# ScalarE writes the masks of two attention stages and the bias of queries and keys into PSUM, and TensorE's products are added onto them

**Profile.** The page is one execution under the profiler, slowest core; times in us unless marked ns, Lnnn a source line. Parts: engine busy times, 40 slices in busy tenths (PEclk is TensorE's granted clock), DMA queues, the critical chain, the costliest instruction groups (busy, mean ns, idle before and its releaser), DMA issues.

```text
span 771.3 us, 48239 instructions
## 1 busy us (share of the span) xinstructions
PE 735.3 (95%) x20274; PEld 505.1 (65%) x20274; DVE 666.3 (86%) x1591; ACT 373.6 (48%) x985; POOL 404.4 (52%) x1094
## 2 busy tenths in 40 slices
PE   3999988999999999978899999999999999999998
PEld 2888865777776777756556666666666666666653
DVE  4789757899999999977678988898898889889986
ACT  4478634566666666634343444444444444443431
POOL 1151255565666667735455656566555655565421
PEclk9999998999999999998999999999999999999999
DMA  9987100000000000000101100110011001100100
GB/s 325 319 272 214 51 2 4 0 0 0 0 0 0 0 0 0 10 18 10 24 18 28 27 25 16 27 27 24 17 27 27 24 17 27 27 20 21 28 15 20
DMA packets 38365, 33.05 MB, mean 43 GB/s; under 512 B 24786, under 2 KB 33570, under 8 KB 38314
## 3 DMA queue, kind: packets, MB, share of 16 engines
q1 hardware_dynamic: 38314, 32.35, 14.0%
HBM read 22.64 MB, written 4.83 MB: 36 GB/s over the span
## 4 chain that ended last, share of the span: by engine, by line
PE 79%; DVE 3%; issue 3%; POOL 1%; ACT 0%; DVEq 0%; POOLq 0%
PE bank L191 17%; PE bank L193 15%; PE bank L192 15%; PE bank L967 6%; PE bank L956 6%; PE bank L274 5%; PE bank L284 5%; PE bank L975 2%; PE bank L200 1%; PE bank L994 1%; PE bank L306 1%; PE bank L1028 1%; PE bank L1046 1%; PE bank L1029 1%; PE bank L294 1%
## 5 line engine op out<-in xcount | busy, mean ns | idle before, releaser
L191 PE MATMUL bank<-we_h,h_t_h 128*128 128x512 f16 x296 | 113.4, 383 | 2.0 <-DVE acc L1275 0.9
L193 PE MATMUL bank<-we_h,h_t_l 128*128 128x512 f16 x296 | 112.9, 381 | 0.2 <-issue 0.2
L192 PE MATMUL bank<-we_l,h_t_h 128*128 128x512 f16 x296 | 112.7, 381 | 0.0
L1275 DVE SCALAR_TENSOR_TENSOR acc<-bank,gate,acc 128x256 f32<-128x256 f32 x222 | 100.5, 453 | 5.0 <-PE bank L193 4.5
L191 PE MATMUL bank<-tokw_h,x_t_h 128*128 128x256 f16 x256 | 71.0, 277 | 12.3 <-DVE x_t_l L689 12.2
L192 PE MATMUL bank<-tokw_l,x_t_h 128*128 128x256 f16 x256 | 71.0, 277 | 0.0
L193 PE MATMUL bank<-tokw_h,x_t_l 128*128 128x256 f16 x256 | 71.0, 277 | 0.0
L967 PEld LDWEIGHTS bank<-fpr_t,v 32*32 32x32 f32 x4736 | 47.8, 104 | 22.0 <-issue 21.5
L1164 ACT ACTIVATE junk<-x 128x256 f32<-128x256 f32 x37 | 15.4, 417 | 92.9 <-DVE x L1328 92.9
L967 PE MATMUL bank<-fpr_t,v 32*32 32x32 f32 x4736 | 52.8, 194 | 6.0 <-issue 6.0
L1284 DVE TENSOR_REDUCE smax<-bank 128x16 f32<-128x512 f32 x37 | 25.6, 692 | 38.0 <-PE bank L956 38.0
(11 more groups left out here) (223 smaller groups left out, 2211.3 us busy)
## 6 DMA issues: line engine op xcount, KB each, us to landing
xbuf<-in_x SPq DMA_DIRECT2D x32, 512.0 KB, 5.4
out<-res SPq DMA_DIRECT2D x36, 128.0 KB
we_s<-in_we SPq DMA_DIRECT2D x4, 512.0 KB, 6.7
inw<-in_in_w SPq DMA_DIRECT2D x1, 768.0 KB, 10.7
hn_t_h<-hn_r_h SPq DMA_TRANSPOSE x37, 2.3
hn_t_l<-hn_r_l SPq DMA_TRANSPOSE x37, 2.4
wrep<-in_w_rep SPq DMA_DIRECT2D x1, 512.0 KB, 5.5
h_all<-in_txt SPq DMA_DIRECT2D x1, 512.0 KB
```

What stands on the lines that cost most here:

```text
L191: nc.tensor.matmul(dst, a_h(c), b_h(c), start=start and c == 0, stop=False)
L192: nc.tensor.matmul(dst, a_h(c), b_l(c), start=False, stop=False)
L193: last = nc.tensor.matmul(dst, a_l(c), b_h(c), start=False, stop=stop and c == chunks - 1)
L1275: nc.vector.scalar_tensor_tensor(out=(res if e == E - 1 else acc)[:, :], in0=b_we[s % 2][:, k * D:(k + 1) * D], scalar=gate[p][:, e:e + 1] ...
```

**Starting point.**

- time, median of 3 runs: 775.76 us (775.63 to 776.11)
- the profiled execution's own time: 773.28 us
- its span in the profile: 771.3 us
- TensorE (PE) busy: 735.3 us, 95%
- VectorE (DVE) busy: 666.3 us, 86%
- ScalarE (ACT) busy: 373.6 us, 48%
- GpSimd (POOL) busy: 404.4 us, 52%
- stretch 250 to 300 us, in stage a: PE 49.97, DVE 48.63, ACT 31.82 us busy of 50
- stretch 400 to 600 us, in stage f: PE 200.00, DVE 177.73, ACT 84.45 us busy of 200
- mask matmuls of stage a (L306), 37: start from 106.5 to 335.1 us
- mask matmuls of stage f (L975), 37: start from 337.5 to 743.6 us
- ScalarE idle before `pr` (L370), until VectorE's `sc`: 68.2 us in 37 turns

**Task.**

```python
h = einsum('bhid,oi,od->bho', x, weighted_sum, weight)      # token mixing, 32 of the 37 tiles
h = concatenate([h, txt], axis=1)
# stage a: attention among the 8 rows that share a position, 16 heads of 16
qkv = layernorm(h) @ in_proj_weight.T + in_proj_bias
attn = softmax(einsum('nhld,nhmd->nhlm', l2norm(q), l2norm(k)) * exp(min(logit_scale, c)))
h = h + (attn @ v * head_scale) @ out_w.T + out_b
# stage f: within a token, attention among its 16 heads, then eight experts
z = rmsnorm(layernorm(h), g1);  q = z @ Wq + bq;  k, v = split((z @ Wdown + bdown) @ Wup + bup)
att = softmax(einsum('bthd,btgd->bthg', q, k) / 4)
x2 = layernorm(h) + einsum('bthg,btgd->bthd', att, v) @ Wo + bo
gate = softmax(rmsnorm(x2, g2) @ Wg + bg)
out = h + x2 + einsum('btd,edf,bte->btf', rmsnorm(x2, g2), We, gate)
```

**Patch.** ScalarE copies three fixed patterns (mask of stage a, mask of stage f, bias of queries and keys) once from PSUM into SBUF, where TensorE's small matmuls put them ahead of the first tile. In each turn ScalarE then copies `am_s` into the score bank of stage a, `fm_s` into that of stage f and `qkb_s` into the bank of queries and keys, and TensorE's products start onto these values (`start=False`). The three small matmuls of each turn (L306, L975 and L200) are gone, but for the mask of the first tile of stage a. On TensorE `turned` and the last of the experts' products move from the end of one turn to the start of the next, behind waits for ScalarE's writes; the order of TensorE's work stays the same.

```diff
+        am_s, fm_s = (sb(n, [P, 512], BF16) for n in ("am_s", "fm_s"))
+        qkb_s = sb("qkb_s", [P, 512])
...
-        def product(dst, a_h, a_l, b_h, b_l, chunks, start=True, stop=True):
+        def product(dst, a_h, a_l, b_h, b_l, chunks, start=True, stop=True, onto=False):
 
             for c in range(chunks):
-                nc.tensor.matmul(dst, a_h(c), b_h(c), start=start and c == 0, stop=False)
-                nc.tensor.matmul(dst, a_h(c), b_l(c), start=False, stop=False)
-                last = nc.tensor.matmul(dst, a_l(c), b_h(c), start=False, stop=stop and c == chunks - 1)
+                nc.tensor.matmul(dst, a_h(c), b_h(c), start=start and c == 0, stop=False, skip_group_check=onto)
+                nc.tensor.matmul(dst, a_h(c), b_l(c), start=False, stop=False, skip_group_check=onto)
+                last = nc.tensor.matmul(dst, a_l(c), b_h(c), start=False, stop=stop and c == chunks - 1,
+                                        skip_group_check=onto)
             return last
...
-        def rows_times(dst, t_h, t_l, w_h, w_l, bias=None):
-
-            last = product(dst, lambda c: t_h[:, c, :], lambda c: t_l[:, c, :], w_h, w_l, KC, stop=bias is None)
+        def rows_times(dst, t_h, t_l, w_h, w_l, bias=None, onto=False):
+
+            last = product(dst, lambda c: t_h[:, c, :], lambda c: t_l[:, c, :], w_h, w_l, KC, start=not onto,
+                           stop=bias is None, onto=onto)
...
-                    wait(pe, a_onl, i - 1)
...
-                    first = isinstance(i, int) and i == 0
-                    if first:
-                        pe.wait_ge(a_qkt, i + 1)
-                    wait(pe, a_sub, i)
-                    pe.wait_ge(a_qkm, i + 1)
-                    nc.tensor.matmul(b_s[:, :], am[:, 0:P], am[:, P:], start=True, stop=True,
-                                     skip_group_check=True)
-                    if not first:
-                        settle(pe, c_in)
-                        pe.wait_ge(a_qkt, i + 1)
+                    if isinstance(i, int) and i == 0:
+                        pe.wait_ge(a_qkt, 1)
+                        nc.tensor.matmul(b_s[:, :], am[:, 0:P], am[:, P:], start=True, stop=True,
+                                         skip_group_check=True)
+                    elif isinstance(i, int):
+                        pe.wait_ge(a_masked, i)
+                    settle(pe, c_in)
+                    pe.wait_ge(a_qkt, i + 1)
                     scores(range(0, 4))
                     scores(range(4, 8)).then_inc(a_s, 1)
...
-                    wait(pe, a_qk, i + 1)
+                    pe.wait_ge(a_biased, i + 3)
                     rows_times(b_qk[p][:, :], *xt[p], lambda c: inw_h[:, c, 0:2 * D],
-                               lambda c: inw_l[:, c, 0:2 * D], slice(0, 2 * D)).then_inc(a_qkm, 1)
+                               lambda c: inw_l[:, c, 0:2 * D], onto=True).then_inc(a_qkm, 1)
...
+                if not isinstance(i, int):
+                    pe.wait_ge(a_qkm, i + 1)
+                    pe.wait_ge(a_masked, i)
+                turned(i - 1)
                 scored(i)
                 summed(i, p)
                 rows(i, p)
-                turned(i)
...
+                if real(i, 2) and part != 1:
+                    if isinstance(i, int) and i == -2:
+                        act.wait_ge(fixed_ready, 3)
+                    wait(act, a_qk, i + 1)
+                    nc.scalar.activation(b_qk[p][:, :], qkb_s[:, :], ACT.Copy).then_inc(a_biased, 1)
...
                     nc.scalar.activation(pr[:, :, :], sc[:, :, :], ACT.Exp).then_inc(a_exp, 1)
+                if real(i, 0) and real(i, 1):
+                    nc.scalar.activation(b_s[:, :], am_s[:, :], ACT.Copy).then_inc(a_masked, 1)
...
+                    if ENTRY <= i < ENTRY + 3:
+                        k = i - ENTRY
+                        act.wait_ge(fixed_ps, k + 1)
+                        nc.scalar.activation((am_s, fm_s, qkb_s)[k][:, :], bank[(0, 1, 7)[k]][:, :], ACT.Copy).then_inc(fixed_ready, 1)
...
+                        pe.wait_ge(consts_ready, 3)
+                        nc.tensor.matmul(bank[0][:, :], am[:, 0:P], am[:, P:], start=True, stop=True).then_inc(fixed_ps, 1)
+                        nc.tensor.matmul(bank[1][:, :], fm[:, 0:P], fm[:, P:], start=True, stop=True).then_inc(fixed_ps, 1)
+                        nc.tensor.matmul(bank[7][:, :], ones3[:, :], brow[:, 0:2 * D], start=True,
+                                         stop=True).then_inc(fixed_ps, 1)
...
+                    if isinstance(i, int):
+                        pe.wait_ge(f_masked, i + 1)
+                    settle(pe, c_in)
                     pe.wait_ge(f_qt, i + 1)
-                    nc.tensor.matmul(b_s3[:, :], fm[:, 0:P], fm[:, P:], start=True, stop=True,
-                                     skip_group_check=True)
                     scores(range(0, 16)).then_inc(f_s, 1)
...
+                if not isinstance(i, int):
+                    pe.wait_ge(f_masked, i + 1)
+                experts(i - 1, 1 - p, 3)
                 scored(i)
...
                 turned_x2(i)
-                experts(i, p, 3)
...
+            def masked(i):
+
+                if real(i, 1):
+                    if isinstance(i, int) and i == -1:
+                        act.wait_ge(a_qk, TILES)
+                    nc.scalar.activation(b_s3[:, :], fm_s[:, :], ACT.Copy).then_inc(f_masked, 1)
...
                 gated(i)
                 down(i)
+                masked(i)
                 squares(i)
                 first(i)
```

More of the change, by code:

```diff
@@ L253, in build @@
                  "a_on", "a_onps", "a_onh", "a_onl", "a_out", "a_h", "half_ready", "a_mean", "a_keep", "p_newton", "p_rn", "p_kpad", "p_bias",
-                 "bvec_ps", "bvec_ready")
+                 "bvec_ps", "bvec_ready", "fixed_ps", "fixed_ready", "a_masked", "a_biased")
         (ls_ready, a_xn, a_xnps, a_xth, a_xtl, a_qkm, a_vm, a_sq, a_qkr, a_v, a_ss, a_half,
@@ L257, in build @@
          a_on, a_onps, a_onh, a_onl, a_out, a_h, half_ready, a_mean, a_keep, p_newton, p_rn, p_kpad, p_bias,
-         bvec_ps, bvec_ready) = map(sem, names)
+         bvec_ps, bvec_ready, fixed_ps, fixed_ready, a_masked, a_biased) = map(sem, names)
         b_xt, b_qk, b_v, b_s, b_o, b_ot = bank[0], (bank[1], bank[7]), *bank[2:6]
@@ L768, in _ @@
                         dve.wait_ge(bvec_ps, 1)
-                        nc.vector.tensor_scalar(bvec[:, :], bank[7][:, 0:D], 1.0 / WS, None, ALU.mult).then_inc(bvec_ready, 1)
+                        nc.vector.tensor_scalar(bvec[:, :], bank[2][:, 0:D], 1.0 / WS, None, ALU.mult).then_inc(bvec_ready, 1)
                     if i == ENTRY + 3:
@@ L805, in _ @@
                         pe.wait_ge(w_lo, attn_pieces)
-                        rows_times(bank[7][:, 0:D], bv_h, bv_l, lambda c: outw_h[:, c, :], lambda c: outw_l[:, c, :],
+                        rows_times(bank[2][:, 0:D], bv_h, bv_l, lambda c: outw_h[:, c, :], lambda c: outw_l[:, c, :],
                                    slice(3 * D, 4 * D)).then_inc(bvec_ps, 1)
+                        pe.wait_ge(consts_ready, 3)
[3 more added lines that the diff above has]
+                                         stop=True).then_inc(fixed_ps, 1)
                     if i == ENTRY:
@@ L928, in build @@
                  "f_wo", "f_x2", "f_ss2", "f_logit", "f_h2ps", "f_h2h", "f_h2l", "f_gate", "f_gmax", "f_gexp", "f_grec",
-                 "f_gmul", "f_we", "f_comb", "f_acc", "f_x1", "p_x1", "p_hx2", "p_t2", "p_r2", "p_latl", "out_done")
+                 "f_gmul", "f_we", "f_comb", "f_acc", "f_x1", "p_x1", "p_hx2", "p_t2", "p_r2", "p_latl", "out_done", "f_masked")
         (f_hn, p_hnl, hn_in, f_q, f_down, f_lat, f_qraw, f_qpad, f_kv, f_kvt, f_qt,
@@ L932, in build @@
          f_wo, f_x2, f_ss2, f_logit, f_h2ps, f_h2h, f_h2l, f_gate, f_gmax, f_gexp, f_grec,
-         f_gmul, f_we, f_comb, f_acc, f_x1, p_x1, p_hx2, p_t2, p_r2, p_latl, out_done) = map(sem, names)
+         f_gmul, f_we, f_comb, f_acc, f_x1, p_x1, p_hx2, p_t2, p_r2, p_latl, out_done, f_masked) = map(sem, names)
         b_q, b_s3, b_o3, b_turn, b_we, b_hn, b_kv = bank[0], bank[1], bank[2], bank[3], bank[4:6], bank[6], bank[7]
@@ L1067, in join @@
                 if t == -1:
+                    a_turned(i - 1)
                     a_scored(i)
@@ L1110, in join @@
                     turned_x2(t)
-                    experts(t, 0, 3)
                 else:
@@ L1220, in join @@
                     a_body(i, p)
+                    masked(t)
                 elif t == 0:
@@ L1424, in _ @@
                 tiles_in_order(pe, turn, 1, 3, start=-1, tail=join, end=TILES + 2)
-                tiles_in_order(pe, body, 2, 1, start=3)
+                tiles_in_order(pe, body, 2, 1, start=3, end=TILES + 3)
             @block.scalar
```

**Predicted.** TensorE was taken to pace stage f and VectorE stage a. The sum was 775.8 - 11.5 (stage f) - 3 (first turns, join) + 1 (one-time copies) = 762.3 us; 762.0 expected, 8 times in 10 between 756 and 768.

**Effect.** Run time went down by 1.4%.

| | before | changed |
|---|---|---|
| time, median | 775.69 us (774.51 to 776.11, 4 runs) | 763.36 us (762.27 to 766.33, 4 runs) |
| ratio, 95% interval | | 0.9858 (0.9828 to 0.9888) |
| profiled execution: time, span | 773.28, 771.3 us | 763.01, 761.2 us |

The change makes the kernel 12.3 us faster (775.69 - 763.36); between the two profiled spans it is 10.1 us.

A forecast was written before the change was run, and what follows sets the result against it.

The forecast's parts named there:

- Which engine paces which stage: Stage f: TensorE sets the pace, VectorE idles about 1.03 us a tile; stage a: VectorE, at 48.63 of 50 us.
- some 0.6 us: Stage a: TensorE loses mask and bias, together some 0.6 us a tile; the steady part was given nothing.
- the main term: Stage f: without the mask matmul, each of 37 tiles becomes 0.31 us shorter, 11.5 us in all.
- the room of VectorE and ScalarE: Stage f: VectorE keeps about 0.7 of 1.03 us; ScalarE, busy 84 of 200 us, fits one more copy a tile.
- The price of the matmul: Stage f: from the mask matmul's start at 510.96 to the scores' start at 511.27 is 0.31 us.
- The first turns and the one-time copies: Stage a's first turns (106 to 160 us) and the join give about 3 us; one-time copies cost about 1 us.
- The other side: Stage a: ScalarE's mask copy delays squares, VectorE waits some 0.4 us a turn, TensorE's clock drops; near 779 us; slower 0.06.

**Why the prediction was right, and where it was not.**

The main cause of the 12.3 us: in stage f, where TensorE sets the pace, a mask matmul that held TensorE for 0.31 us left its order in every one of 37 turns. With the change in stage f alone the kernel took 763.6 us, 9.5 us less than the kernel before beside it (773.1); with the change in stage a alone it took 769.6 us, 3.5 us less.

**Which engine paces which stage.** The prediction gave stage f to TensorE and stage a to VectorE, although TensorE was busy for 49.97 of 50 us in one and 200 of 200 in the other. It told them apart by VectorE's gaps: 1.03 us a turn before the scores in stage f, next to none in stage a. That held. Taking two small matmuls from TensorE in stage a left its turn at 6.09 us (6.11 before), while TensorE's busy time fell from 49.97 to 43.09 of 50 us. Shortening one VectorE reduction by 0.26 us shortened the changed kernel's turn by 0.25 us (6.09 to 5.84), and the old kernel's only to 6.03 us, which is TensorE's own work of a turn there. So before the change TensorE stood only 0.08 us under VectorE; after it the two small matmuls leave 0.73 us more room (0.41 for the bias, 0.32 for the mask). The prediction had put that room at some 0.6 us: it counted the step behind the bias, and the step ahead of it fell too, from 0.31 to 0.22 us. Since TensorE does not hold this stage, its sum is not touched by that. The Trainium skill, "Perfetto Trace Analysis", "Identifying the Most-Contended Engine", says that matmul busy time is not a good measure of how close TensorE is to its limit, since its instructions are pipelined. The trace agrees in that 49.97 of 50 us busy did not mean that TensorE held the turn.

**The size of the gain in stage f.** 37 turns of 0.31 us, 11.5 us, was the main term, and this is the term that was mis-sized: 31 steady turns gave 7.6 us, 0.245 us each. One turn of two went from 11.06 to 10.75 us, the full 0.31; the other from 11.12 to 10.94. In that one TensorE now ran into GpSimd. TensorE's product of the latent (`wu_c`, `lat_h`) comes only once GpSimd has written `lat_l`, and in every second turn GpSimd reaches `lat_l` behind ten small instructions and the restart of its loop. With those ten moved behind `lat_l` the turns took 10.76 us, and the 31 turns 2.5 us less. The prediction had checked the room of VectorE and ScalarE and not that of GpSimd, for which the same product's weight load had already waited 0.17 to 0.19 us in the same turns of the kernel before; in the changed kernel it waits 0.43 us. The first five turns of stage f gave 0.8 us in place of 1.5; the granted clock there was 0.92 (360 to 400 us) against 0.96, and 0.77 against 0.89 just before (330 to 360 us). These five turns took 60.8 to 63.7 us over the profiles of seven kernels, so 0.8 us there is within their scatter.

**The price of the matmul.** It was read from start to start, not from its duration of 0.38 us, and held: the scores now start 0.31 us behind the last product's start. The Trainium skill, "TensorE: Matmul & The Clock Gate", "Wait — 56ns, not 53.3ns?", puts matmuls of 512 columns 216 ns apart at 2.4 GHz and 427 ns at 1.2 GHz. The trace agrees for products that follow one another, 0.22 us (0.43 us at the lower clock). Around the mask each step was 0.31 us. By the rule alone, as an estimate, 37 masks would be 8.0 us. That lies near the 8.3 us that stage f gave, but not for this reason: half of the steady turns gained the whole 0.31 us, and the others lost a part of it to the wait for `lat_l`. The same skill, "TensorEngine Tiling (Array Packing)", "Key Properties", says that a change of the tiling mode drains TensorE; a step of 0.31 in place of 0.22 us fits that, and no run here isolates it.

**The first turns and the one-time copies.** Minus 3 and plus 1 us were forecast. The one-time copies cost nothing that can be seen: the kernel with the change in stage f alone has them, and its first softmax step of stage a started at 107.2 us, against 108.0 before. What did cost is ScalarE's write of the bias. At the first turn of stage a TensorE had to wait 2.14 us until ScalarE had written the bias, against 1.42 us where TensorE adds it, and then ran at the lower clock, 0.50 from 104 to 107 us:

```profile
103.68 0.38 PE L193 MATMUL bank<-inw_h,xt_h 128*128 128x512 f16 x1 [2.14 <-ACT bank L366]
...
104.24 0.63 PE L195 MATMUL bank<-inw_h,xt_l 128*128 128x512 f16 x1
104.67 0.63 PE L193 MATMUL bank<-inw_h,xt_h 128*128 128x512 f16 x1
```

The same place with stage a as before (and the new stage f), where the products keep 0.22 us:

```profile
103.01 0.38 PE L193 MATMUL bank<-inw_h,xt_h 128*128 128x512 f16 x1 [1.42 <-PEq L536]
...
103.44 0.38 PE L195 MATMUL bank<-inw_h,xt_l 128*128 128x512 f16 x1
103.65 0.38 PE L193 MATMUL bank<-inw_h,xt_h 128*128 128x512 f16 x1
```

All four kernels that have the new stage a show the 2.14 us and then products 0.43 us apart, and their first `smax` came at 109.0 to 109.4 us; the three with the old stage a show 1.42 us and none of this there, and theirs came at 107.2 to 108.0. The sixth came at 142.7 us in the changed kernel and at 143.5 to 143.8 in the others with the new stage a, at 142.4 to 144.5 with the old one: the first turns gained nothing that stands out from that scatter. The 3 us forecast for them and the join are not shown by any run; the 2.9 us that the five first turns took less between the two profiled spans are within it.

**The other side.** ScalarE's mask copy was feared to delay the squares that VectorE's next reduction needs. It did not in the steady turns: VectorE's reduction of them, `ss`, had no wait there, the turn stayed at 6.09 us, and the granted clock at 1.00 although TensorE now idles in each turn. ScalarE's copies took 0.58 us from bfloat16 and 0.63 us from float32, as estimated.

**The end of the kernel.** Of the 3.5 us measured with the change in stage a alone, 0.6 lie in its steady turns; most of the rest is in first turns, which scatter more than that. The 0.9 us at the end do repeat. In the three kernels with the old stage a TensorE pauses for 0.91 to 0.97 us at the expert products, some 7 us behind the last `smax`; in the four with the new one it does not. In two of the three the profile puts the pause down to VectorE's `acc`. In the third, with stage a as before and stage f new, it falls between two products of one chain and shows no wait:

```profile
744.12 0.39 PE L193 MATMUL bank<-we_h,h_t_h 128*128 128x512 f16 x1
745.44 0.39 PE L194 MATMUL bank<-we_l,h_t_h 128*128 128x512 f16 x1 [0.93 <-issue]
```

The same place in the changed kernel:

```profile
742.03 0.39 PE L193 MATMUL bank<-we_h,h_t_h 128*128 128x512 f16 x1
742.26 0.38 PE L194 MATMUL bank<-we_l,h_t_h 128*128 128x512 f16 x1
```

What makes the pause, and why it goes with stage a, no run shows.

**How close the sum came.** 762.3 us was forecast and 763.36 measured, and part of that is luck. Between the two profiled spans the gain is 10.1 us and not the 13.5 of the sum: stage f gave 8.3 us in place of 11.5, and all the rest 1.8 us in place of 2, though not where it was forecast. The medians differ by 2.2 us more than the spans, because the kernel before scatters: its four runs beside the changed kernel have a median of 775.7 us, its 19 runs of a later set 773.1.

**What to carry to other kernels.**

A matmul moved off TensorE is worth its step from start to start, and only in stages where another engine idles until TensorE's result; a busy TensorE does not tell such a stage, the gaps of the engine that reads its banks do. Before counting on the whole step in every turn, look at each engine that TensorE waits for even briefly, GpSimd included: the first of them takes the rest of the gain, and moving work that is not urgent behind the result that TensorE needs gives it back. The Trainium skill, "PSUM — Partial Sum Buffer", "The four PSUM rules", says that a product without the start flag adds to what ScalarE wrote only where an earlier matmul has written since the last clearing; no run here shows the case where it has not, but the first tile of stage a keeps its TensorE mask.

**What was not expected of the hardware.**

- A small matmul of 3 rows and 512 columns between products of 128 rows costs 0.41 us of TensorE's order (0.63 against 0.22 us from the product before to the one behind), twice the 0.22 us by which products of 512 columns follow one another.
- 2.14 us of idle TensorE ahead of stage a were followed by 2 to 3 us of work at the lower clock, products of 512 columns 0.43 us apart (granted clock 0.50 from 104 to 107 us in the changed kernel); with 1.42 us of idle at the same place they stayed 0.22 us apart. It was so in all four profiles with the longer wait and in all three with the shorter.
- Steady turns repeat to 0.01 to 0.02 us between profiles of different kernels; what scatters by 1 to 3 us are the first turns of each stage. TensorE pauses there, within runs of small matmuls, for up to 2.2 us at a time with no wait that the profile shows; in the first five turns of stage a these pauses add up to 1.6 to 4.3 us, from kernel to kernel.
